# Batch 0's tokens enter F1's first three up products alone, batch 1's output product in two steps, all small roots as powers on GpSimd

## The diff under test

Every reciprocal square root of a variance goes from the nine VectorE instructions to two on GpSimd: variance plus epsilon, then a power of -0.5, with a semaphore there and one back. (The norms of queries and keys keep the VectorE chain.) Batch 1's output product sums its first three groups of heads ahead of the last slot's value product, and the last group after it. Batch 0's two tiles are normed, turned and split by themselves; the up products of F1's units 0 to 2 are done for them, and their half of the router's logits, while VectorE norms batch 1. Then six of the clock-keeping products stand where eight stood ahead of F1, and batch 1's halves of these units follow. The down products of F1's two ungated units come one unit later.

```diff
     def down_slot(self, u):
-        return u + 3 if u < self.gated[0] else max(u + 3, GATES_IN + 3 + (u - self.gated[0] + 1) // 2)
+        return u + 4 if u < self.gated[0] else max(u + 3, GATES_IN + 3 + (u - self.gated[0] + 1) // 2)
+EARLY_UPS = 3
...
+            def inverse_root(v, n, at, count, own_count, mul=1.0, add=LN_EPS):
+                to = rs[:, 1, at:at + n]
+                pool.wait_ge(r_given, count)
+                pool.tensor_scalar(to, v, mul, add, ALU.mult, ALU.add).then_inc(pool_own, 1)
+                pool.wait_ge(pool_own, own_count)
+                pool.tensor_tensor(to, to, minus_half[:, 0:1].to_broadcast([P, n]), ALU.pow).then_inc(r_made, 1)
...
             for m in range(SLOTS):
                 for t in range(2):
                     p_normed(m, t)
+                if m == SLOTS - 1:
+                    inverse_root(c_mv[:, :, 1], 2, 0, 4, 9)
+                    inverse_root(mv[:, 0:2, 1], 2, 2, 5, 10)
                 for u in rest[m * len(rest) // SLOTS:(m + 1) * len(rest) // SLOTS]:
                     w1_lo_part(u)
+            inverse_root(c_mv[:, :, 1], 2, 0, 6, 11)
+            inverse_root(mv[:, 2:4, 1], 2, 2, 7, 12)
...
+                else:    # F1
+                    keep_clock_up(1, to=A_BANKS[1])
+                    pe.wait_ge(S.x_hi, 1)
+                    for u in range(EARLY_UPS):
+                        split_done(u)
+                        for second in (False, True):
+                            if second and u == 2:
+                                pe.wait_ge(c_yd, NB)
+                            for q in (0, 1):
+                                up_half(u, 0, q, second)
+                    pe.wait_ge(S.x_lo, 1)
+                    logits(range(2))
+                    for u in range(EARLY_UPS):
+                        for second in (False, True):
+                            up_half(u, 0, 2, second)
+                    keep_clock_up(6, to=G_BANKS[0])
+                    pe.wait_ge(S.rows, 2)
+                    turn_half(S, 1)
+                    keep_clock_up(1, parts=2, to=G_BANKS[0])
+                    pe.wait_ge(S.x_hi, 2)
+                    for u in range(EARLY_UPS):
+                        ...    # up_half(u, 1, q, second), six each; logits(range(2, TILES)) after four
...
+                    if m == SLOTS - 1:
+                        pe.wait_ge(c_o, SLOTS - 1)
+                        pe.wait_ge(c_yd, 1)
+                        c_out(1, (0, 1, 2))
                     c_values(m)
-                for w in END:
-                    c_work(w)
+                S = S_OF[L1.name]
+                pe.wait_ge(S.rows, 1)
+                turn_half(S, 0)
+                pe.wait_ge(c_o, SLOTS)
+                c_out(1, (3,)).then_inc(c_y, 1)
...
             pass_c()
-            keep_clock_up(8)
             ffn(L1, w1_hi, w1_lo, lambda u: pe.wait_ge(w1_lo_made, u + 1))
...
-                rows_in(slice(0, 2))
+                rows_in(slice(0, 2), 5, 2).then_inc(S_OF[L1.name].rows, 1)
                 c_y_stats(1)
+                x_low(L1, 0)
                 c_add(1)
```

More of the change, by code:

```diff
@@ L234, in build @@
         ctx_hi, ctx_lo = (sb(n, [P, CTX], F32R) for n in ("ctx_hi", "ctx_lo"))
-        warm = sb("warm", [P, 1])
+        warm, minus_half = sb("warm", [P, 1]), sb("minus_half", [P, 1])
         g2 = sb("g2", [P, TILES, P], F32R)
@@ L337, in build @@
         rw_ready, gate_ready, own = sem("rw_ready"), sem("gate_ready"), sem("dve_own")
+        r_given, r_made = sem("variances_given"), sem("inverse_roots_made")
         a_k, a_mctx, a_mean, a_om, a_xq, a_t, a_xqT, a_qp, a_vp, a_barred, a_q, a_vbd, a_s, a_sm, a_exp, \
@@ L353, in build @@
                 "c_squares", "c_sums", "c_values_read", "c_norms", "c_ctx_keys_normed", "c_keys_normed", "c_qk_turned", "c_qT", "c_kT"))
-        c_s, c_sm, c_nb, c_exp, c_rd, c_pn, c_pt, c_p0, c_p1, c_p2, c_pv, c_o, c_y, c_yd, c_x = (sem(n) for n in (
+        c_s, c_sm, c_nb, c_exp, c_rd, c_pn, c_pt, c_p0, c_p1, c_p2, c_pv, c_o, c_y, c_yd = (sem(n) for n in (
             "c_scores", "c_masked", "c_bias", "c_exp", "c_sum_reciprocals", "c_p_normed", "c_p_turned", "c_pT0",
-            "c_pT1", "c_pT2", "c_pv", "c_oT", "c_y", "c_y_read", "c_x"))
+            "c_pT1", "c_pT2", "c_pv", "c_oT", "c_y", "c_y_read"))
         class FfnSems:
@@ L407, in bank_of, with bank_of_out, parts_of @@
             return bank[5 + WORK.index(w) % 2]
+        def bank_of_out(b, t):
+            return bank_of(("o", b, 0)) if t == 0 or b == 0 else bank_of(("o", 0, 0))
+        def parts_of(L):
+            return [slice(0, TOK)] if L is L0 else [slice(b * NT, (b + 1) * NT) for b in range(NB)]
         def sum_at(kind, t):
@@ L490, in wa_lo_part @@
                 lo_part(wa_raw, wa_hi, wa_lo, *WA_PIECES[n]).then_inc(wa_lo_made, 1)
+            pool.memset(minus_half[:, :], -0.5).then_inc(pool_own, 1)
+            pool.wait_ge(pool_own, 1)
+            inverse_root(mv[:, 1:4, 1], 3, 1, 1, 2)
             pool.wait_ge(first_loaded, 16)
             pool.tensor_copy(barred[:, :], pad).then_inc(pool_own, 1)
-            pool.wait_ge(pool_own, 1)
+            pool.wait_ge(pool_own, 3)
             pool.tensor_tensor(barred[:, :], barred[:, :], C("barred"), ALU.add).then_inc(pool_own, 1)
-            pool.wait_ge(pool_own, 2)
+            pool.wait_ge(pool_own, 4)
             pool.tensor_scalar(mneg[:, :], barred[:, :], 1.0, BARRED, ALU.min, ALU.mult).then_inc(a_barred, 1)
@@ L502, in _ @@
                 pool.tensor_copy(rw_r[:, r0:r0 + n], rw[:, c0:c0 + n]).then_inc(pool_own, 1)
-            pool.wait_ge(pool_own, 4)
+            pool.wait_ge(pool_own, 6)
             for r0, c0, n in ((0, 0, E0), (2 * E0, E0, E1)):
@@ L515, in _ @@
                 w0_lo_part(u)
+            inverse_root(mv[:, :, 1], TILES, 0, 2, 7)
             pool.wait_ge(S_OF[L0.name].rows, 1)
@@ L528, in _ @@
             rest = list(range(W1_IN_L0, L1.units))
+            inverse_root(mv[:, :, 1], TILES, 0, 3, 8, 1.0 + LN_EPS, LN_EPS * LN_EPS)
             pool.wait_ge(c_rq, 1)
@@ L641, in ffn, with logits @@
                 S, G = S_OF[L.name], L.gates
-                def logits():
-                    pe.wait_ge(S.x_lo, 1)
+                def logits(tiles=range(TILES)):
                     r0 = 0 if L is L0 else 2 * E0
-                    for t in range(TILES):
+                    for t in tiles:
                         o, part = t * 2 * L.E, slice(t * P, (t + 1) * P)
@@ L652, in logits, with up_half @@
                                        start=False, stop=True, skip_group_check=True)
-                    mm.then_inc(S.logits, 1)
+                    return mm
+                def up_half(u, b, q, second):
+                    w, part = L.width[u], slice(b * NT, (b + 1) * NT)
+                    to, at = (b_bank(u), L.at(u) + w) if second else (a_bank(u), L.at(u))
+                    wt, xt = ((w_hi, xs_hi), (w_lo, xs_hi), (w_hi, xs_lo))[q]
+                    return pe.matmul(to[0:w, part], wt[:, at:at + w], xt[:, part], start=(q == 0), stop=(q == 2))
                 def up(u):
@@ L669, in up @@
                         if u == 0 and n == 4:
-                            logits()
+                            pe.wait_ge(S.x_lo, 1)
+                            logits().then_inc(S.logits, 1)
                         wt, xt = ((w_hi, xs_hi), (w_lo, xs_hi), (w_hi, xs_lo))[q]
@@ L688, in ffn @@
                     pe.wait_ge(a_rows, 1)
[L689 to L693, removed]
-                    pe.wait_ge(late_loaded, 16)
-                keep_clock_up(1, wo1[:, :, :], A_BANKS[1], 2)
-                pe.wait_ge(S.x_hi, 1)
+                    pe.wait_ge(S.rows, 1)
+                    for t in range(TILES):
+                        mm = pe.transpose(bank[X_BANK][:, t * P:(t + 1) * P], xn[:, t, :], eye[:, :])
@@ new lines, in ffn @@
+                    mm.then_inc(S.turned, 1)
+                    pe.wait_ge(late_loaded, 16)
+                    keep_clock_up(1, wo1[:, :, :], A_BANKS[1], 2)
+                    pe.wait_ge(S.x_hi, 1)
+                else:
+                    keep_clock_up(1, to=A_BANKS[1])
+                    pe.wait_ge(S.x_hi, 1)
+                    for u in range(EARLY_UPS):
[5 more added lines that the diff above has]
+                                up_half(u, 0, q, second)
+                    pe.wait_ge(S.x_lo, 1)
+                    logits(range(2))
[8 more added lines that the diff above has]
+                    for u in range(EARLY_UPS):
+                        steps = [(second, q) for second in (False, True) for q in range(3)]
+                        if u == 0:
+                            steps.sort(key=lambda step: step[1] == 2)
+                        for n, (second, q) in enumerate(steps):
+                            if u == 0 and n == 4:
+                                pe.wait_ge(S.x_lo, 2)
+                                logits(range(2, TILES)).then_inc(S.logits, 1)
```

(77 more changed lines are left out.)

## The program it belongs to

```python
x = x + tanh(g_xattn[0]) * L0_xattn(ln(x), ctx)        # 16 heads, rope, causal
x = x + tanh(g_ffn[0])   * L0_ffn(ln(x))               # F0: 4 experts x 512, top 2, silu gated
x = x + tanh(g_xattn[1]) * L1_xattn(ctx, ln(x))        # 8 heads x 64, l2-normed q and k, 320 keys
x = x + tanh(g_ffn[1])   * L1_ffn(ln(x))               # F1: shared + 8 experts x 341, top 4

def L1_xattn(...):                       # per batch
    ...
    return layer_norm(out @ Wo, ln_o_w, ln_o_b)
def L1_ffn(x, ...):
    gate = x @ Wg.T + routing_bias       # top 4 of 8, softmax over them
    out = swiglu(x, Ws1, Ws2, Ws3)       # the shared expert
    eo = (silu(x @ W1) * (x @ W2)) @ W3  # each expert
    return out + sum_e eo[e] * weights[e]
```

## Where the time went without the edit

| what | value |
|---|---|
| median of 3 runs | 226.21 us (225.56 to 239.22) |
| the profiled execution's own time | 224.11 us |
| its span | 222.3 us |
| granted TensorE clock of the core | 0.981 |
| PE / DVE / ACT / POOL busy | 187.8 / 142.8 / 129.3 / 120.4 us |
| small GpSimd tensor-tensor, 128x8 f32, mean of one | 204 ns |
| F0's rows: `keep_clock_up(4)` on PE ends; xn of tiles 0 and 2 ends on ACT | 28.22 us; 29.02 us |
| rows of L1's attention: last xn ends on DVE; `keep_clock_up(3)` on PE ends | 77.88 us; 79.07 us |

### One profiled run, no edit

One profiled execution on the slowest core, in us unless ns is written; L12 is line 12 of the kernel. 1 busy time (PEld: TensorE's weight loads), 2 busy tenths in 40 slices (PEclk: granted clock), 3 DMA queues, 4 the chain that ended last, 5 costly groups with the idle time before them and its releaser, 6 DMA issues.

```text
span 222.3 us, 3056 instructions; the slowest of 8 cores (220.4 to 222.3 us)
## 1 busy us (share of the span) xinstructions
PE 187.8 (84%) x929; PEld 130.4 (59%) x929; DVE 142.8 (64%) x410; ACT 129.3 (58%) x277; POOL 120.4 (54%) x129
## 2 busy tenths in 40 slices
PE   0689879899994988777968999679989899999982
PEld 0548557588872635435544575454657688888851
DVE  1867637765661847758986666878485656656541
ACT  3159359998854348879858858520164744554441
POOL 0289464697698000219779989800004766565560
PEclk9999999999998599999999999999999999999998
DMA  6899999500000000000000000000000000000001
GB/s 119 188 258 316 325 309 338 197 0 0 3 1 0 0 1 0 0 1 3 0 0 3 0 1 3 0 0 0 3 0 0 0 1 4 0 0 0 0 0 47
DMA packets 4993, 11.80 MB, mean 53 GB/s; under 512 B 497, under 2 KB 2290, under 8 KB 4850
## 3 DMA queue, kind: packets, MB, share of 16 engines
q1 hardware_dynamic: 4258, 10.07, 15.5%
q0 software_dynamic: 144, 1.18, 1.6%
q10 hardware_dynamic: 576, 0.38, 0.7%
HBM read 11.36 MB, written 0.26 MB: 52 GB/s over the span
## 4 chain that ended last, share of the span: by engine, by line
PE 46%; DVE 18%; ACT 15%; POOL 7%; issue 6%; DMA 5%; SPq 1%; POOLq 1%; DVEq 0%; ACTq 0%
PE bank L672 17%; PE bank L683 9%; POOL h_lo L473 5%; DVE sc L1326 4%; DMA w_raw<-in_w 3%; ACT sc L1013 3%; PE bank L808 2%; PE bank L777 2%; DMA wA<-in_wA 2%; PE bank L740 2%; PE bank L748 2%; PE bank L548 2%; PE bank L792 2%; PE bank L718 2%; ACT act_t L929 1%
## 5 line engine op out<-in xcount | busy, mean ns | idle before, releaser
L473 POOL TENSOR_TENSOR h_lo<-h,h_hi 128x512 fp32r<-128x512 f32 (+1 forms) x40 | 51.2, 1292 | 47.7 <-ACT h_hi L938 47.6
L460 POOL TENSOR_TENSOR w_lo<-w_raw,w_hi 128x384 fp32r<-128x384 f32 (+1 forms) x40 | 39.3, 1005 | 8.1 <-DVE xn L1199 3.8
L1250 DVE TENSOR_TENSOR h<-act_t,bank 128x512 f32<-128x512 f32 (+1 forms) x38 | 26.0, 688 | 25.5 <-ACT act_t L929 25.3
L929 ACT ACTIVATE act_t<-bank 128x512 f32<-128x512 f32 (+1 forms) x40 | 23.7, 598 | 26.8 <-PE bank L672 26.8
L672 PE MATMUL bank<-xs_hi,w_hi 128*128 128x512 f32 (+1 forms) x80 | 31.8, 398 | 0.5 <-ACT xs_hi L941 0.5
L672 PE MATMUL bank<-xs_hi,w_lo 128*128 128x512 f32 (+1 forms) x80 | 31.5, 394 | 0.0
L672 PE MATMUL bank<-xs_lo,w_hi 128*128 128x512 f32 (+1 forms) x80 | 31.3, 395 | 0.0
L481 POOL TENSOR_TENSOR sc<-sc,small 128x320 f32<-128x320 f32 x32 | 22.3, 722 | 12.6 <-DVE small L1337 12.0
L1261 DVE TENSOR_TENSOR h<-h,bank 128x512 f32<-128x512 f32 (+1 forms) x38 | 25.6, 686 | 3.1
L938 ACT CAST h_hi<-h 128x512 fp32r<-128x512 f32 (+1 forms) x40 | 24.2, 614 | 4.6 <-DVE h L1250 2.2
L1013 ACT ACTIVATE sc<-sc,small,rqb 128x320 f32<-128x320 f32 x32 | 20.7, 647 | 8.7 <-DVE small L1330 8.6
(11 more groups left out here) (216 smaller groups left out, 323.9 us busy)
## 6 DMA issues: line engine op xcount, KB each, us to landing
w_raw<-in_w SPq DMA_DIRECT2D x7, 576.0 KB, 19.4
w_raw<-in_w SPq DMA_DIRECT2D x8, 384.0 KB, 9.5
sel<-in_sel POOLq DMA_DIRECT2D x1, 1152.0 KB, 12.2
wa_raw<-in_wa SPq DMA_DIRECT2D x2, 384.0 KB, 15.7
w_raw<-in_w SPq DMA_DIRECT2D x1, 573.0 KB, 23.1
x_res<-in_x SPq DMA_DIRECT2D x2, 128.0 KB, 6.7
wA<-in_wA SPq DMA_DIRECT2D x1, 256.0 KB, 4.3
wo<-in_wo SPq DMA_DIRECT2D x1, 256.0 KB, 11.2
```

The lines of the kernel that those rows point to most:

```text
L460: return pool.tensor_tensor(lo[:, at:at + width], raw[:, at:at + width], hi[:, at:at + width].bitcast(F32), ALU.subtract)
L473: pool.tensor_tensor(h_lo[0:w, u % HS_BUFS, :], h32[0:w, u % H_BUFS, :], h_hi[0:w, u % HS_BUFS, :].bitcast(F32), ALU.subtract).then_inc(S. ...
L929: act.activation(act_t[0:w, u % 2, :], a_bank(u)[0:w, :], ACT.Silu).then_inc(S.silu, 1)
L1250: ins_ = dve.tensor_tensor(h, a, b, ALU.mult)
```

## Measured

Change in run time: -1.6%.

The changed kernel takes 222.40 us (median of 4 runs, 222.0 to 222.76), against 226.13 us before (median of 4 runs, 225.56 to 239.22). The ratio is 0.9843, with a 95% interval of 0.9811 to 0.9874: 3.7 us less. (The run of 239.22 us was taken in the chip's slower state, with a lower granted clock on some cores, and counts in the median but not in the ratio.)

What follows compares the result with a forecast made beforehand. The prediction took F1 from 175 us on as bound by TensorE, busy 40.00 of 40 us. Gains of 0.5 + 2.6 - 0.3 = 2.8 us at F1 and 0.4 us at F0 sum to 3.2 us: 223.0 us, range 221.2 to 225.4.

Steps and rivals of the forecast that it cites:

- TensorE can't use that: Entry to F1: chain of roots ends 4 us sooner, but clock-keeping products end about 157.2 us; batch 1's products start 0.5 us earlier.
- The 2.6 us of F1 work ahead of them is the gain proper: Entry to F1: 18 half-width up products and half the logits, done before batch 1's products, gain 2.6 us less new idle time.
- the later down products: F1 before silu: placing two down products later returns most of about 1.4 us new TensorE idle time, leaving net 0.3 us.
- Say 0.7 us a root: Chain ahead of F1: each root, two GpSimd instructions near 0.2 us each, takes 0.7 us with semaphores instead of 1.8 us.
- I count 0.4 us: F0's entry: its root brings at most 0.8 us, clock-keeping products ending at 28.22 against 29.02 us; 0.4 counted, as weight loads follow.
- The second attention's rows: L1's attention: its rows gain nothing, since the clock-keeping products there already end after xn.

## Review

### Why the prediction was right in sum, and where its steps failed

The prediction was 223.0 us (221.2 to 225.4); the kernel took 222.40 us, against 226.13 us before. The direction and the size held. One central step of the account did not, and that the sum came out all the same was in part luck.

**The main cause of the gain.** Two things make the kernel faster. First, F1's down products of units 0 and 1 come one unit later. Before, TensorE stood idle for 1.24 us in front of down product 0, until the third silu had freed the bank that the down products sum into, and for 0.63 us in front of a later one, until GpSimd had made the remainder of h. Unit 4's up product stood behind down product 0 with nothing of its own left to wait for. With this one number changed in the kernel before, the stretch from the router to F1's closing transposes fell from 58.00 to 56.41 us, and the kernel took 222.61 us against 224.58 us beside it (ratio 0.9911). With it put back in the changed kernel, the stretch was 57.99 us again. Second, the stretch from the attention's last value product to the router fell from 12.97 to 11.59 us. Up to the turning of batch 1's rows both kernels take 9.6 us: the time set free there by the output product in two steps is filled with batch 0's early products. Behind it 0.5 us are gained since two tiles are turned and rounded and not four (1.33 to 0.84 us), and 0.9 us since half of the ups and logits ahead of the router are already done (2.02 to 1.12 us). Together the two bring 3.0 us; 0.4 us at F0's entry come to it and 0.6 us at the start are lost.

**"TensorE can't use that": right.** The prediction said that the clock-keeping products, not the shorter chain of roots, set when batch 1 enters F1, that batch 1's products start 0.5 us sooner and the router 1.5 us sooner. Measured from the last value product: 0.5 and 1.4 us sooner, with the rows ready 3.4 us before TensorE turned them. With four of the six products taken out the kernel took 218.30 us, and this stretch was 3.3 us shorter.

**"The 2.6 us of F1 work ahead of them is the gain proper": wrong.** The step took F1 for bound by TensorE's amount of work from the router on. It is bound there by a chain of waits: router, its exponential, the load of silu's table (1.28 us), the first silus, h. Unit 3's up product starts 3.1 us behind the router whether or not batch 0's ups were done early, so the products moved ahead left 1.35 us of idle time behind them, where the kernel before had none. With no early up product at all the stretch behind the router was 56.39 us, the same as with them; only the 1.1 us that had stood ahead of the logits were lost (222.78 us). The prediction counted the later down products merely as returning that idle time; they were the gain. Behind the router the forecast was 1.3 us (1.6 us of the products less 0.3 us of idle time), and 1.6 us were measured, all from the order: that the two lie so near is luck.

**"Say 0.7 us a root": too small.** From the end of the statistics to the first use a root of two values takes 1.09 us, of four values 1.44 us, against 1.8 us on VectorE. The power alone takes 0.69 us for two values, 0.87 us for three and 1.04 us for four. At F1's second root this cost nothing, since the clock-keeping products hid it.

**F0's root, "I count 0.4 us": right in size, not in reason.** The stretch fell from 5.16 to 4.79 us, the 0.37 us by which a root of four got shorter (1.8 less 1.44 us), and the weight loads and the clock-keeping products had no part in it: on the slowest core of each kernel TensorE still waits for the rows, 0.67 us where it was 1.04 us. The second attention's rows gained nothing, as predicted: from F0's closing transposes to their own turning it takes 6.07 us, against 6.16 us before.

**Not in the prediction: what the powers do elsewhere.** With all roots back on VectorE the kernel took 223.87 us (ratio 0.9965), and the last stretch ahead of the router was 12.80 us. The reason is batch 0's root: GpSimd is splitting weights at that time, three of the nine VectorE instructions take 0.9 us each instead of 0.16 us, and TensorE waits 1.50 us for batch 0's rows. As powers the roots stand in GpSimd's own order ahead of that splitting. The very first root goes the other way: it holds back the mask's work on GpSimd, and TensorE's first products of the mask start at 9.49 us; with that root alone on VectorE they start at 7.96 us, the first attention's output product comes 0.8 us sooner, and the kernel took 221.36 us (ratio 0.9874, which by itself does not tell it from the changed kernel's 0.9843).

**What stays open.** The four stretches sum to 2.7 us, and the timed medians differ by 3.7 us; the remaining 1.0 us shows in no stretch of the traces and may be scatter between runs, which is not shown; the kernel before alone took 226.13, 224.83 and 224.58 us in three groups of runs. The output product in two steps was never taken back by itself, so its own share is not measured.

### What to carry to other kernels

Work moved ahead of a wait pays only up to the next latency chain: look for what the engine would do in the place that the work leaves, and put there what is ready (here the next up product in front of a down product that still waits for its bank). Filler that keeps the clock up is sized to the chain that it covers; when the chain gets shorter, cut it too, or it becomes the bound. A helper engine is in order as well: ask of each small operation given to it what stood there and who waits for that, since the same move can gain 1.2 us at one place and lose 0.6 us at another.

### What the runs showed of the hardware

Small VectorE instructions are stretched while GpSimd works on large tiles: the 128x2 instructions of a root took 0.98, 0.92 and 0.90 us during three 128x384 splits of 2.89 us in sum, and 0.16 us once these had ended, so each waited for about one whole GpSimd instruction. The Trainium skill, "SBUF — State Buffer", section "Who interferes with whom", says that the two engines share a pair of ports held for a full instruction, and that a VectorE instruction of two SBUF inputs, or one in a 2-port mode, waits for it; the durations here agree.

A power of -0.5 on GpSimd costs by the value: 0.69, 0.87 and 1.01 to 1.04 us for 2, 3 and 4 values a partition, about 0.17 us each on top of 0.34 us (0.69 less twice 0.17), where an ordinary tensor-tensor of 128x8 takes 204 ns. For these few values it beats nine VectorE instructions near 0.2 us each; by the same slope an estimate for eight values is 0.34 + 8 x 0.17 = 1.7 us, as much as the nine instructions take together, so the advantage would be gone.

TensorE kept its upper clock level of 2.4 GHz (granted clock 1.00 in each window of F1) over the new 1.35 us of idle time, and with two clock-keeping products in the place of six (1.00 on all eight cores from 145 to 175 us).
